# Three reorderings in a decoder layer: a row copy, a weight chunk and the first attention rows

## The chip, the cores and the metric

The kernel runs on the eight cores of one Trainium2 chip, one sequence of 128 tokens on each core; the cores don't speak to each other. The metric is the device time of the slowest core, in microseconds (us), the median of several executions.

## The reference

One decoder layer: three blocks, each with a layer norm ahead of it and a residual sum behind it. The first, a state-space mixer, is where most of the time goes:

```python
proj = jnp.einsum('bsd,ed->bse', x, in_proj_w)
gate = proj[..., :INTER]
hBC = proj[..., INTER:INTER + CONV_DIM]
dt = proj[..., INTER + CONV_DIM:]
...
hBC = jax.nn.silu(jnp.transpose(xc, (0, 2, 1)))
...
Y_diag = jnp.einsum('bzlhn,bzshn,bhzls,bzshp->bzlhp', Cc, Bc, L, xch)
...
g = y * jax.nn.silu(gate)
...
return jnp.einsum('bsi,oi->bso', out, out_proj_w)
```

Here hBC goes through a causal convolution of four taps, L is the exponential of differences of the cumulated dt * A, and g is scaled by the root mean square of its group before the last product. The second block is attention of the 128 tokens over a context and themselves (16 heads of 96, in four groups), the third a linear layer with a low-rank addition.

## The kernel before

Everything is in 32-bit floats, with 128 tokens on the partitions. The mixer's 8192 inner columns are cut into 16 chunks of 512 (NB = 16). For each step t there are a chunk "hs t" and a chunk "gate t" of the input projection and a chunk "out t" of the output projection, of 1 MB each. CHUNKS is the list of all weight chunks in the order of their loads: hs 0, B 0, C 0, hs 1, gate 0, hs 2, gate 1, hs 3, out 0, gate 2, hs 4, out 1 and so on. They go through a ring of six slots (RING, L341); a load waits until the chunk six places ahead of it in the list is used up.

From hs 3 and gate 2 on a weight chunk of a projection is split into a high part, rounded by ScalarE (`take`, L461), and a low part, the rest, subtracted by VectorE (`take_l`, L308). Three products (xh with high, xh with low at L945; xl with high at L951) then replace the slower full product. The out chunks are not split (out_sum at L945).

The order of work on each engine is written by hand; engines meet at semaphores. A step t runs as follows. TensorE projects hs t + 2 (`project`), ScalarE copies the result out of PSUM (`rows`, tile pre, L461), TensorE transposes it (`rows_transposed`, L916), ScalarE does the first tap of the convolution (`first_tap`, L509), VectorE the other three (`taps`, L764), ScalarE the silu (L516). TensorE transposes the result back (`hs_transposed`), ScalarE copies it to hsT, GpSimd scales it by dt (xch), and TensorE multiplies it by the decays (`mixed`, L1026). VectorE adds (ysum, L822) and multiplies by the gate (g, L827), TensorE transposes g (`g_transposed`, L916), VectorE weights it (gm, L784), and TensorE multiplies by the out chunk of the step before (`out_product`). The transposes of g in step t also wait until the taps of the next hs are done, since both use the same PSUM bank.

The decays are exponentials of differences that a product of seg_l and seg_r gives (`decay_logs`, L1016 and L1017). These two tiles hold the cumulated sums, which are stored to memory (cum_scratch) and read back in another layout, by DMAs that SyncE issues between the weight chunks: eight for seg_l (L370), two for the first quarter of seg_r (s_seg) and two of 48 KB each for the rest (s_seg2, L373). TensorE waits for s_seg2 at the head of step t = 0, ahead of the product `mixed(0)`; the data of the rest is used from step 2 on.

In the attention, for each group kv of four heads, VectorE copies the transposed probabilities (prT), takes the high part of wo kv + 1 (`take_h`), finds the maximum of the next scores (mx, L860) and their negative (nm, L862), takes the low part of wo kv + 1, and then divides the attention sums by the denominators (at, L887, "attention rows"). TensorE transposes these rows next, and then the probabilities of the next group, which ScalarE's exponentials (pr, L647) have made.

Of the kernel before, what the change touches and what calls it, by code (L numbers as in the profile page):

```python
# [22 lines left out]
NB = INTER // CH  # L23
# [23 lines left out]
def schedule():  # L47

    project, units, chunks = [], [], []

    def add(kind, i, unit):
        project.append((kind, i))
        chunks.append((kind, i))
        if unit:
            units.append((kind, i))

    for kind, i in START:
        add(kind, i, True)
    add("hs", 1, True)
    add("gate", 0, False)  # L60
    for t in range(NB):
        if t + 2 < NB:
            add("hs", t + 2, True)
        for kind, i in extra(t):
            add(kind, i, True)
        if t >= 1:
            chunks.append(("out", t - 1))
        if t + 1 < NB:
            add("gate", t + 1, False)
    chunks += [("out", NB - 1), ("wk", 0), ("wq", 0), ("wv", 0)]  # L70
    chunks += [("wq", kv) for kv in range(1, XKV)] + [("wo", kv) for kv in range(XKV)]
    chunks += [("lora", 0), ("ffn", 0)]
    return project, units, chunks
# [9 lines left out]
PROJECT, UNITS, CHUNKS = schedule()  # L83
# [26 lines left out]
def decoder_layer(nc, x_d, ctx_d, w_in, w_dt, conv_w, conv_b, dt_bias, a_log, d_skip, norm_w, w_out,  # L110
# [3 lines left out]
    with ExitStack() as ctx:  # L114
# [122 lines left out]
        s_cum, s_seg, s_seg2 = sem("cum_stored"), sem("first_seg_loaded"), sem("seg_loaded")  # L237
# [95 lines left out]
        @block.sync  # L333
        def _(sp):
            def chunk(n):
                kind, i = CHUNKS[n]
                if n >= RING:
                    for done_, value in freed(*CHUNKS[n - RING]):
                        sp.wait_ge(done_, value)
                data = w_in[first[kind] + i] if kind in first else src[kind][i] if kind in src else whole[kind]  # L340
                sp.dma_start(ring[:, n % RING, 0:chunk_cols(kind)], data).then_inc(s_w[n % RING], 16)  # L341

            first = {"gate": 0, "hs": NB, "B": 2 * NB, "C": 2 * NB + NBC}
            src = {"out": w_out, "wq": wq_d, "wo": wo_d}
            whole = {"wk": wk_d, "wv": wv_d, "lora": lora_d, "ffn": w_ffn}
            sp.dma_start(res[:, :], x_d).then_inc(s_x, 16)
            for tile, value in ((dtb, dt_bias), (al, a_log)):
                sp.dma_start(tile[:, :].rearrange("p (u k j) -> p u k j", k=4, j=4), value.rearrange("(k u j) o -> o u k j", k=4, j=4)).then_inc(s_par0, 16)
            sp.dma_start(wdt[:, :, :].rearrange("p k h -> p (k h)"), w_dt).then_inc(s_wdt, 16)
            chunk(0)  # L350
            chunk(1)
            for tile, value in ((cb, conv_b), (dsk, d_skip), (nw, norm_w)):
                sp.dma_start(tile[:, :], value).then_inc(s_par, 16)
            sp.dma_start(cw[:, :, :].rearrange("p t k -> p (t k)"), conv_w).then_inc(s_par, 16)
            for n in range(2, 5):
                chunk(n)

            sp.wait_ge(s_ch, 1)
            sp.dma_start(cum_d[0], cum_h[:, :].bitcast(F32)).then_inc(s_cum, 16)
            sp.wait_ge(s_dc, DT_OPS)  # L360
            sp.dma_start(cum_d[1], cum_l[:, :].bitcast(F32)).then_inc(s_cum, 16)
            chunk(5)
            sp.wait_ge(s_cum, 32)
            sp.wait_ge(s_quad, 6)
            byblock = cum_d.rearrange("r (u k j) l -> r k j u l", k=4, j=HB)
            byrow = cum_d.rearrange("r (u k j) l -> r k u (j l)", k=4, j=HB)
            for k in range(4):
                for r in range(2):
                    at0 = 32 * k + 2 + HB * r
                    sp.dma_start(seg_l[at0:at0 + HB, :, k, :].bitcast(F32), byblock[r, k]).then_inc(s_seg, 16)  # L370
            for us, done_ in ((slice(0, 1), s_seg), (slice(1, NB // 4), s_seg2)):
                for r in range(2):
                    sp.dma_start(seg_r[r:128:32, us, :].bitcast(F32), byrow[r, :, us, :]).then_inc(done_, 16)  # L373
            for n in range(6, len(CHUNKS)):
                chunk(n)
                if n == RING + 4:
                    sp.dma_start(cin[:, :], ctx_d).then_inc(s_ctx, 16)
                    sp.dma_start(lw[:, :], lora_w).then_inc(s_par2, 16)
            sp.wait_ge(s_res, NG)
            sp.dma_start(bias[:, :], bias_d).then_inc(s_bias, 16)  # L380
            for n, part in enumerate((slice(0, D // 2), slice(D // 2, D))):
                sp.wait_ge(s_yo, n + 1)
                sp.dma_start(out_d[:, part], yo[:, part]).then_inc(s_end, 16)
            sp.wait_ge(s_end, 32)
# [74 lines left out]
        def _(act):  # L459
# [3 lines left out]
            def take(kind, i):  # L463
                take_high(act, "act", copy, kind, i)
# [66 lines left out]
            def decays(b):  # L531
                act.wait_ge(s_diff, b + 1)
                if b >= DECAYS:
                    act.wait_ge(s_y, b - DECAYS + 1)
                nc.scalar.activation(decay[:, b % DECAYS].rearrange("p h l -> p (h l)"), DF[:, :], ACT.Exp).then_inc(s_exp, 1)  # L535
# [38 lines left out]
            for t in range(NB):  # L574
                late = burst(t)
                for b in late[:1]:
                    decays(b)
                take("hs", t + 3)
                if t + 2 < NB:
                    rows("hs", t + 2)  # L580
                for b in late[1:2]:
                    decays(b)
                for kind, i in extra(t + 1):
                    take(kind, i)
                if late and t + 2 < NB:
                    first_tap("hs", t + 2)
                for b in late[2:3] if t else []:
                    decays(b)
                if t < NB - 1:
                    take("out", t)  # L590
                if t == NB - 2:
                    act.wait_ge(s_cinT, 1)
                    copy(ch[:, :, :], tiles(T1[:, :]), s_ch2)
                    take("out", NB - 1)
                if t == NB - 1:
                    take("wk", 0)
                if not late and t + 2 < NB:
                    first_tap("hs", t + 2)
                if t == 0:
                    decays(late[2])  # L600
                    hs_rows(1)
                squares(t)
                for kind, i in extra(t):
                    rows(kind, i)
                for b in late[3:]:
                    decays(b)
                take("gate", t + 2)
                if t + 1 < NB:
                    if t:
                        hs_rows(t + 1)  # L610
                    gate(t + 1)
                for kind, i in extra(t - 1):
                    silu(kind, i)
                if t + 2 < NB:
                    silu("hs", t + 2)
                for kind, i in extra(t):
                    first_tap(kind, i)
# [66 lines left out]
        def _(dve):  # L684
# [25 lines left out]
            def take_l(kind, i):  # L710
                take_low(dve, tt, kind, i)
# [162 lines left out]
            for kv in range(XKV):  # L874
                dve.wait_ge(s_pT, kv + 1)
                if kv:
                    dve.wait_ge(s_av, kv)
                nc.vector.tensor_copy(prT[:, 0], tiles(T1[:, :])).then_inc(s_pTv, 1)
                if kv + 1 < XKV:
                    take_h("wo", kv + 1)  # L880
                    maximum(kv + 1)
                    take_l("wo", kv + 1)
                dve.wait_ge(s_av, kv + 1)
                dve.wait_ge(s_rd, kv + 1)
                if kv >= 2:
                    dve.wait_ge(s_atT, kv - 1)
                tt(at[:, kv % 2].rearrange("p (h c) -> p h c", h=XG), PJ[0][:, 0:XW].rearrange("p (h c) -> p h c", h=XG),  # L887
                   rden[:, kv, :].unsqueeze(2).broadcast_to([128, XG, XD]), ALU.mult).then_inc(s_at, 1)
                dve.wait_ge(s_ath, kv + 1)
                if kv >= 2:  # L890
                    dve.wait_ge(s_used, done("wo", kv - 2))
                tt(atl[:, kv % 2], tiles(T0[:, 0:XW]), ath[:, kv % 2].bitcast(F32), ALU.subtract).then_inc(s_atl, 1)
                if kv + 1 < XKV:
                    inverse(kv + 1)
# [429 lines left out]
```

## Time and profile before

| what | value |
|---|---|
| three runs | 323.32, 324.56, 324.64 us; median 324.56 |
| profiled execution | 323.32 us, span of its slowest core (5) 321.6 us |
| spans of the cores | 316.5 to 321.6 us |
| busy share of the span on core 5 | TensorE 93%, VectorE 75%, ScalarE 61%, GpSimd 23% |
| chain that ended last | TensorE 74%, ScalarE 9%, VectorE 6%, issue 5%, DMA 4% |
| DMA | 66.26 MB, mean 206 GB/s |

A span goes from a core's first to its last instruction. PE is TensorE's matmuls, DVE is VectorE, ACT is ScalarE, POOL is GpSimd, SPq is SyncE's queue of DMA issues. The chain is followed back from the last instruction, at each step to what released it. In a timeline row, "[2.88 <-ACT pre L461]" means that the engine stood 2.88 us and that ScalarE's write of pre released it. The column PEclk is TensorE's granted clock as a share of 2.4 GHz.

### The profile page before, as it was taken

The page shows a single profiled execution, that of the slowest core. Times are in us where ns is not written, and L with a number is a line of the kernel's source. Part 1 is how long each engine was busy: PE and PEld are TensorE (multiplying, and loading weights), DVE is VectorE, ACT ScalarE, POOL GpSimd, SP SyncE. Part 2 cuts the span into 40 slices and gives each one's busy share as a digit, 9 for nine tenths or more (in the row PEclk, how much of TensorE's full clock was granted, in tenths as well). Part 3 has the DMA queues.
Part 4 walks back from the last instruction along what each step waited for, and adds up shares of the span by engine and source line. Part 5 has one row for each costly group of instructions (what it writes and reads, how often), then busy time and mean ns, then how long its engine had stood idle before and what let it go on. Part 6 is the DMA issues. An engine that isn't in the chain of part 4 may idle for free.

```text
span 321.6 us, 4345 instructions; the slowest of 8 cores (316.5 to 321.6 us)
## 1 busy us (share of the span) xinstructions
PE 300.3 (93%) x1483; PEld 224.7 (70%) x1483; DVE 240.7 (75%) x441; ACT 197.5 (61%) x317; POOL 73.6 (23%) x70
## 2 busy tenths in 40 slices
PE   5899998699998989999899999999999999989986
PEld 4744576377777676668577786777776668978865
DVE  1179567949599979598989977789966756568654
ACT  3257759758785863969657686975462656454301
POOL 3700202023308130235042050323225210000004
PEclk9999999699999999999999999999999999999999
DMA  5995799546559595818295691946964429700000
GB/s 142 299 301 180 220 322 322 231 150 241 187 206 300 223 297 228 321 71 289 104 364 163 259 340 65 375 130 269 331 248 141 160 79 355 289 2 0 0 2 34
DMA packets 11558, 66.26 MB, mean 206 GB/s; under 512 B 1776, under 2 KB 2800, under 8 KB 4752
## 3 DMA queue, kind: packets, MB, share of 16 engines
q1 hardware_dynamic: 11536, 65.98, 58.0%
q8 instruction: 12, 0.20, 0.3%
q14 instruction: 10, 0.08, 0.1%
HBM read 65.58 MB, written 0.39 MB: 205 GB/s over the span
## 4 chain that ended last, share of the span: by engine, by line
PE 74%; ACT 9%; DVE 6%; issue 5%; DMA 4%; SPq 1%; POOL 0%; DVEq 0%; ACTq 0%; POOLq 0%
PE project L945 22%; PE out_sum L945 18%; PE project L951 8%; PE transposed L916 8%; PE mixed L1026 6%; ACT high L461 3%; PE decay_logs L1161 2%; DMA ring<-w_in_dram 2%; DVE bc L764 2%; PE decay_logs L1016 2%; PE project L1186 2%; PE decay_logs L1017 2%; DMA wdt<-w_dt_dram 1%; ACT bc L509 1%; ACT conv L516 1%
## 5 line engine op out<-in xcount | busy, mean ns | idle before, releaser
L308 DVE TENSOR_TENSOR low<-ring,high 128x2048 fp32r<-128x2048 f32 (+1 forms) x40 | 87.5, 2205 | 6.7 <-ACT high L461 3.5
L461 ACT ACTIVATE high<-ring 128x2048 fp32r<-128x2048 f32 (+1 forms) x35 | 64.1, 1833 | 5.4 <-DMA ring<-w_in_dram 5.4
L945 PE MATMUL out_sum<-ring,gm 128*128 128x512 f32 x128 | 60.0, 613 | 0.0
L945 PE MATMUL project<-high,xh 128*128 128x512 f32 (+1 forms) x140 | 56.6, 404 | 0.3 <-ACT xh L461 0.3
L431 POOL TENSOR_TENSOR xch<-hsT,dtT 128x512 f32<-128x512 f32 x16 | 19.8, 1239 | 158.1 <-ACT hsT L461 158.1
L945 PE MATMUL project<-low,xh 128*128 128x512 f32 (+1 forms) x140 | 54.0, 386 | 0.0
L764 DVE SCALAR_TENSOR_TENSOR conv<-transposed,cw,conv 128x127 f32<-128x127 f32 (+2 forms) x192 | 50.6, 339 | 4.5 <-ACT conv L509 4.5
L945 PEld LDWEIGHTS out_sum<-ring,gm 128*128 128x128 f32 x128 | 24.4, 198 | 24.8 <-issue 24.4
L951 PE MATMUL project<-high,xl 128*128 128x512 f32 (+1 forms) x140 | 37.0, 386 | 0.0
L1026 PEld LDWEIGHTS mixed<-xch,decay 128*128 128x128 f32 x256 | 30.8, 192 | 1.5 <-issue 0.5
L509 ACT ACTIVATE conv<-transposed,cb,cw 128x128 f32<-128x128 f32 x64 | 24.1, 458 | 12.4 <-PE transposed L916 12.4
L1026 PE MATMUL mixed<-xch,decay 128*128 128x64 f32 x256 | 30.3, 271 | 0.0
L951 PEld LDWEIGHTS project<-high,xl 128*128 128x128 f32 x140 | 26.1, 189 | 5.4
L945 PEld LDWEIGHTS project<-high,xh 128*128 128x128 f32 x140 | 26.4, 189 | 4.6 <-ACT xh L461 0.5
L945 PEld LDWEIGHTS project<-low,xh 128*128 128x128 f32 x140 | 26.4, 189 | 4.2
L784 DVE TENSOR_TENSOR gm<-transposed,nw 128x512 f32<-128x512 f32 x16 | 11.0, 689 | 22.0 <-PE transposed L916 22.0
L945 PE MATMUL project<-ring,xT 128*128 128x512 f32 x56 | 25.6, 594 | 0.0
L397 POOL TENSOR_TENSOR gr<-gv,half 128x1 f32<-128x1 f32 x8 | 19.8, 2481 | 24.4 <-DVE gv L791 24.1
L539 ACT ACTIVATE ysum<-g 128x512 f32<-128x512 f32 x16 | 10.2, 635 | 22.8 <-DVE g L827 22.8
L777 DVE TENSOR_TENSOR decay<-decay,cbm 128x1024 f32<-128x1024 f32 x16 | 21.0, 1310 | 1.9 <-ACT decay L535 1.7
L535 ACT ACTIVATE decay<-decay_logs 128x1024 f32<-128x1024 f32 x16 | 16.4, 1027 | 8.7 <-PE decay_logs L1017 8.7
L435 POOL TENSOR_TENSOR dhs<-hsT,dsk 128x512 f32<-128x512 f32 x16 | 21.7, 1355 | 0.0
(165 smaller groups left out, 419.2 us busy)
## 6 DMA issues: line engine op xcount, KB each, us to landing
ring<-w_in_dram SPq DMA_DIRECT2D x36, 1024.0 KB, 10.6
ring<-w_out_dram SPq DMA_DIRECT2D x16, 1024.0 KB, 8.0
ring<-wq_dram SPq DMA_DIRECT2D x4, 768.0 KB, 5.9
ring<-wo_dram SPq DMA_DIRECT2D x4, 768.0 KB, 8.6
ring<-w_ffn_dram SPq DMA_DIRECT2D x1, 1024.0 KB, 6.6
ring<-wk_dram SPq DMA_DIRECT2D x1, 768.0 KB, 4.3
ring<-wv_dram SPq DMA_DIRECT2D x1, 768.0 KB, 4.2
ring<-lora_dram SPq DMA_DIRECT2D x1, 512.0 KB, 6.6
```

Source lines behind the costliest of these rows:

```text
L308: subtract(lo, raw, hi.bitcast(F32), ALU.subtract).then_inc(s_low, 1)
L397: pool.tensor_tensor(dst, src, half[:, :], ALU.pow).then_inc(done, 1)
L431: pool.tensor_tensor(xch[:, t % 2].rearrange("p (h c) -> p h c", h=HB), rows, dtT[:, heads].unsqueeze(2).broadcast_to([128, HB, HP]), ALU. ...
L435: pool.tensor_tensor(dhs[:, :].rearrange("p (h c) -> p h c", h=HB), rows, dsk[:, heads].unsqueeze(2).broadcast_to([128, HB, HP]), ALU.mult ...
L461: nc.scalar.activation(dst, src, ACT.Copy, **kw).then_inc(done, 1)
L509: nc.scalar.activation(unit_out(kind, i)[:, c, :], unit_bank(kind, i)[:, c * S:(c + 1) * S], ACT.Identity, scale=cw[:, tile + c, TAPS - 1: ...
L764: stt(dst[:, c, back:S], src[:, c * S:(c + 1) * S - back], cw[:, tile + c, tap:tap + 1], dst[:, c, back:S], ALU.mult, ALU.add).then_inc(s_ ...
L777: tt(m, m, cbm[:, b // BPG:b // BPG + 1, :].broadcast_to([128, HB, S]), ALU.mult).then_inc(s_m, 1)
L916: ins = nc.tensor.transpose(dst[0:src.shape[1], c * S:(c + 1) * S], src, ident[:, :])
L945: ins = mm(dst, x, w, start=start and k == 0, stop=stop and not lows and k == len(terms) - 1)
L951: ins = mm(dst, x, w, start=False, stop=stop and k == len(lows) - 1)
L1026: ins = mm(Y[:, h * HP:(h + 1) * HP], decay[:, t % DECAYS, h, :], xch[:, t % 2, h * HP:(h + 1) * HP], start=True, stop=True)
```

## The change

Three pieces of work change their place in the hand-written order of an engine. No instruction is added or removed.

On SyncE, the load of the chunk of gate 1 (number 6 in the list) is issued ahead of the last two reloads of seg_r, no longer behind them. On ScalarE, in step t = 1 only, the copy of the rows of hs 3 goes ahead of the rounding of hs 4 (`take("hs", t + 3)`). On VectorE, in the attention group kv = 0 only, the low part of wo 1 goes behind the attention rows.

```diff
             for us, done_ in ((slice(0, 1), s_seg), (slice(1, NB // 4), s_seg2)):
+                if done_ is s_seg2:
+                    chunk(6)
                 for r in range(2):
                     sp.dma_start(seg_r[r:128:32, us, :].bitcast(F32), byrow[r, :, us, :]).then_inc(done_, 16)
-            for n in range(6, len(CHUNKS)):
+            for n in range(7, len(CHUNKS)):
                 chunk(n)
...
                 for b in late[:1]:
                     decays(b)
+                if t == 1:
+                    rows("hs", 3)
                 take("hs", t + 3)
-                if t + 2 < NB:
+                if t != 1 and t + 2 < NB:
                     rows("hs", t + 2)
...
                 if kv + 1 < XKV:
                     take_h("wo", kv + 1)
                     maximum(kv + 1)
-                    take_l("wo", kv + 1)
+                    if kv:
+                        take_l("wo", kv + 1)
...
                    rden[:, kv, :].unsqueeze(2).broadcast_to([128, XG, XD]), ALU.mult).then_inc(s_at, 1)
+                if kv == 0:
+                    take_l("wo", 1)
                 dve.wait_ge(s_ath, kv + 1)
```

## Rows read from the trace of the kernel before

**Rows 1.** Spans and mean granted clock by core.
```profile
core 0: 320.9 us, clock 0.995
...
core 5: 321.6 us, clock 0.989
```

**Rows 2.** Chain that ended last, core 5: start us, us, what.
```profile
45.27 1.73 PE mixed L1026 x16
...
57.25 1.80 ACT high L461
59.05 0.50 ACT pre L461
59.59 1.11 PE transposed L916 x4
60.71 5.69 PE out_sum L945 x8
...
66.83 1.87 PE project L945 x8
68.70 0.94 PE project L951 x4
...
77.88 3.43 PE out_sum L945 x8
```

**Rows 3.** Stages of core 5: us, busy by engine, PEclk, DMA share, GB/s.
```profile
58.00:65.00 7.00, 5.41 (x10) 2.83 (x11) 6.92 (x14) 5.30 (x9) 0.00 (x0) 0.52 0.43 172
...
284.00:290.00 6.00, 4.54 (x37) 4.21 (x36) 4.63 (x8) 3.61 (x11) 0.00 (x0) 1.00 0.01 3
```

**Rows 4.** Timeline of TensorE, core 5: start, us, instruction, [idle before].
```profile
59.59 1.11 PE L916 MATMUL transposed<-ident,pre 128*128 128x128 f32 x4 [2.88 <-ACT pre L461]
...
284.57 1.92 PE L1186 MATMUL project<-v,prT 128*128 128x96 f32 x16
287.95 0.55 PE L916 MATMUL transposed<-ident,at 128*128 128x128 f32 x3 [1.46 <-DVE at L887]
288.33 0.60 PE L1174 MATMUL transposed<-ident,pr 128*128 128x128 f32 x4
```

**Rows 5.** Timeline of TensorE, core 6.
```profile
38.18 1.96 PE L945 MATMUL project<-ring,xT 128*128 128x512 f32 x4 [1.26 <-DMA ring<-w_in_dram]
```

**Rows 6.** Timeline of VectorE, core 5.
```profile
56.76 4.62 DVE L308 TENSOR_TENSOR low<-ring,high 128x2048 fp32r<-128x2048 f32 x2
...
62.62 3.15 DVE L764 SCALAR_TENSOR_TENSOR conv<-transposed,cw,conv 128x127 f32<-128x127 f32 x12
...
285.67 1.76 DVE L308 TENSOR_TENSOR low<-ring,high 128x1536 fp32r<-128x1536 f32 x1
287.34 0.55 DVE L887 TENSOR_TENSOR at<-project,rden 128x384 f32<-128x384 f32 x1
...
291.13 1.23 DVE L860 TENSOR_REDUCE mx<-decay_logs 128x4 f32<-128x1024 f32 x1
```

**Rows 7.** Chain that ended last, core 0.
```profile
60.79 5.13 PE out_sum L945 x8
...
69.16 0.44 PE transposed L916 x4
```

**Rows 8.** Timeline of VectorE, core 0.
```profile
63.16 3.16 DVE L764 SCALAR_TENSOR_TENSOR conv<-transposed,cw,conv 128x127 f32<-128x127 f32 x12
```

**Rows 9.** Timeline of ScalarE, core 5.
```profile
101.47 1.91 ACT L461 ACTIVATE high<-ring 128x2048 fp32r<-128x2048 f32 x1 [2.61 <-DMA ring<-w_in_dram]
...
287.51 0.21 ACT L647 ACTIVATION_READ_ACCUMULATOR pr<-decay_logs,nm 128x1 f32 x1
```

**Rows 10.** SyncE's DMA issues, timeline of core 5.
```profile
30.38 2.27 SPq L373 DMA_DIRECT2D seg_r<-cum_scratch  x4
32.69 0.93 SPq L341 DMA_DIRECT2D ring<-w_in_dram  x2
```

**Rows 11.** DMA issues of core 5, 32.6 to 33.0: count, KB, us to landing.
```profile
ring<-w_in_dram SPq DMA_DIRECT2D x1, 1024.0 KB, 7.0
```

## The prediction

> **What bounds the kernel now.** I read the spans of the cores first, since the time is that of the slowest: core 5 (321.6 us) ends it, core 0 is 0.7 us behind [rows 1]. The profiled execution took 323.32 us, so 1.7 us lie around the span. The other two runs shown took 324.56 and 324.64; I make the sum against 323.32 and carry the difference over to the median, 324.56.
>
> Then the page's share of engines and the chain that ended last: TensorE is busy 93% of the span and holds 74% of the chain, so an edit pays only where TensorE waits on something. Three places matter, one for each edit. In step t = 1 the chain leaves TensorE: ScalarE rounds the high part of hs 4 (1.80), copies the rows of hs 3 (0.50), and only then TensorE transposes them and multiplies the out chunk [rows 2]. That out product has eight matmuls and takes 5.69 us at 60.71 and 3.43 at 77.88 [rows 2]. The reason is in the stage table: from 58 to 65 the granted clock averages 0.52, so nearly all of it is at 1.2 GHz of the two levels 1.2 and 2.4 [rows 3]. Before it fell TensorE had stood 2.88 us for those rows [rows 4]; all eight cores show such a pause (2.87 or 2.88) and the fall. In the attention, group kv = 0, TensorE stands 1.46 us for the attention rows while VectorE makes a low part first [rows 4]. At the start core 6 waits 1.26 us for the chunk of gate 1 [rows 5]; core 1 and core 3 show 0.83 at that place, cores 0, 2, 4, 5 and 7 none.
>
> **Rows of hs 3 ahead of the high part of hs 4.** No work is added or removed; two instructions change places on ScalarE. The copy waits for the projection of hs 3, for older transposes and for its buffer, all long past at 57.25, so it starts there and not at 59.05: 1.80 us earlier, ending at about 57.75 [rows 2]. TensorE's pause shrinks from 2.88 to about 1.1.
>
> What is late next? TensorE from 57.8: transposes (1.11 at most), out product 3.43 at full clock, transposes 0.44, projection of gate 2 1.87 + 0.94 [rows 2, 7]. That is 7.8, so TensorE reaches the transposes of g at 65.6 at the latest, where it came at 69.64 (68.70 + 0.94). But these also wait for VectorE's taps of hs 3. VectorE makes the low part of hs 4 second in the pair at 56.76, straight behind ScalarE's high part; then come the sum, the gating product and the taps from 62.62 to 65.77 [rows 6]. The high part now comes 0.50 later, since the copy stands ahead of it, and so does all this: taps end at about 66.3. With 0.1 for the handover (an estimate from the 0.04 between the copy's end and the transposes) TensorE starts them at 66.4, and loses some 0.2 more by starting from a standstill. So core 5 gains 69.64 - 66.4 - 0.2 = 3.0 us: the cover of the later high part is gone, and a new TensorE wait of 0.8 to 1.3 us on VectorE stands there.
>
> The same on core 0, where the fall of the clock was shorter (out product 5.13): taps ended at 66.32, so now 66.8, handover 66.9, instead of 69.16 [rows 7, 8]: 2.3 less 0.2 = 2.0 to 2.1 us. The same sum on the others gives 3.3 on cores 2 and 4, 2.0 on 1, 3 and 7, 1.8 on 6. After it, ScalarE goes on earlier by as much (its exponentials of step 2 follow these taps), and loads are issued when TensorE frees ring slots, so they move along.
>
> The clock is the unknown here: does it stay up after 1.1 us, and after the new wait? The nearest row that speaks is the 1.46 us pause in the attention, in a stretch that keeps 1.00 [rows 3, 4]; above it stands 2.88 with a fall. Both new pauses lie nearer the first, so I take no fall. If it fell at the old place as before, the path above is longer by 5.69 - 3.43 = 2.3 on core 5 and 1.7 on core 0 [rows 2, 7], of which the new wait covers 0.8 to 1.3: gain left about 1.6 on both.
>
> **First attention rows ahead of a low part.** VectorE runs the low part of wo 1 from 285.67 to 287.34, then the rows; the attention product ended at 286.49 (284.57 + 1.92) [rows 4, 6]. With the order changed the rows start at 286.52, 0.8 earlier, and TensorE transposes them at 287.15. Behind them the transposes of the next probabilities wait for ScalarE's exponentials, which end at 287.72: start at 287.8 instead of 288.33, so 0.55 is left [rows 4, 9]. The low part now ends at 288.7, and VectorE's next links follow it: low part of the attention, reciprocal, copy, high part of wo 2, maximum. I get the maximum (291.13 before) at 290.75 [rows 6], so from there the group moves by 0.4, and the rows of kv = 1, made behind it, hold TensorE to the same 0.4. The low part of wo 1 is read only two groups later, near 299. Taken: 0.4; ends 0 (the maximum takes all back) and 0.8 (nothing else late).
>
> **Chunk of gate 1 ahead of the last reloads.** The four reloads of the rows take SyncE 2.27 us from 30.38, the chunk follows at 32.69 and lands 7.0 later [rows 10, 11]. Two of the four now stand behind it: issue 1.15 earlier, landing near 38.5 on core 5. Hs 3 and all behind it on SyncE are issued when they were. On cores 1, 3 and 6 this removes 0.8 to 1.2 us of waiting. On cores 0 and 5, which set the time, TensorE did not wait there: worth 0. Its cost would be the reloads' lateness: TensorE needs them ahead of the mixed product at 45.27 [rows 2], or 6.8 after the chunk's new landing. The row cannot show when they land (bound below by their issue, 0.5 later than now; above by the need), and I take it hidden.
>
> The Trainium skill speaks against this move (DMA: Bandwidth & Descriptors, section Queues, rings and completion order): descriptors on one engine are consumed in ring order, so the 96 KB of reloads stand behind a megabyte. By that they come after the chunk, near 39, still 6 us before their need, and the sum stays; it is why the rival below has a chance at all.
>
> **Sum.** Core 0: 320.9 - 2.0 - 0.4 = 318.5. Core 5: 321.6 - 3.0 - 0.4 = 318.2. Core 0 becomes the slowest, 3.1 under the present end. That is 320.2 for the profiled execution and 321.4 for the median.
>
> **Rivals.**
> *The clock falls all the same.* At the old place the gain of the slow cores is 1.6 + 0.4 = 2.0, time 322.5. At the new wait for the taps a fall would cost what it costs now, 1.7 to 2.3, out of 3.1: 323.3 to 323.8. For it: that wait follows the other pause closely. Against it: dense matmuls lie between them, and 1.46 us leave the clock up.
> *Loads take the gain back.* On core 5 ScalarE waits 2.61 us at 101.47 for a chunk [rows 9]. If loads ended by the memory's pace and not by their issue, an earlier TensorE would only wait longer there, by 1 to 2 us: 322.5 to 323.5. Against it: from 58 to 65 the DMA share is 0.43 [rows 3], the ring is full and the queue stands still, so there is room.
> *The copy does not start earlier,* held by a wait that I overlooked: then only the 0.4 is left, 324.2. All its releasers are past by the trace.
> *Slower: the reloads come late.* Every core's TensorE waits for them ahead of the first mixed product, though their data is used steps later. It costs nothing until they land 6.8 us after the chunk, and decides from about 11.5 us after it (6.8, the 3.1 gained, and 1.6 for the bound): time 327.7 at 13 us. Against it: a whole megabyte needs 7.0 [rows 11].
> *More:* the early chunk also brings the later loads forward on the slow cores, or less is lost at the handovers: 320.2.
>
> **How the numbers follow.** A measurement of this kernel tells about 0.5%, 1.6 us, from no change: faster means under 322.9. Chances: forecast 0.60 (its own range 320.5 to 322.4), clock at the old place 0.08, clock at the new wait 0.10, loads 0.10, no earlier copy 0.04, reloads late 0.03, more 0.05. Faster: the forecast but for 0.02, half to most of the clock and load cases (0.14 of 0.28), and more: 0.77. Slower 0.03, the rest 0.20 within. The range 319.8 to 323.5 takes in the old-place fall, the loads and the extra gain, and leaves out the late reloads, the copy that does not move and the dear half of the new fall.
>
> **What would show it.** Right: TensorE's pause ahead of the rows of hs 3 is near 1.1; the out product behind it takes 3.4; a new wait of about 1 us on the taps stands ahead of the transposes of g; the pause at the first attention rows is near 0.65, the next exponentials' transposes 0.55 earlier and the group behind 0.4; gate 1's wait on the early cores is gone; core 0 or 5 ends it near 318.4. Wrong: a granted clock of 0.5 anywhere between 55 and 75, a longer load wait at 100, or a TensorE wait ahead of the first mixed product.

## The result, and the profile after

The changed kernel takes 322.28 us in the median of 15 runs, beside 323.94 for the kernel before on the same chip: the ratio is 0.9932 [0.9905, 0.9958], or 2.2 us less (1.4 to 3.1). The forecast was 3.1 less, 321.4 us. In a second comparison the same kernel gave 0.9874 [0.9824, 0.9924], 4.1 us less. (In some executions the cores of one die run at a lower clock and end some 16 us later; ratios and mean spans here leave those cores out, the two medians above do not.) The profiled execution took 320.5 us, against 323.32.

The time is that of the slowest of eight cores, and which core that is varies. So I also read the mean span of all cores over all runs: 318.5 to 318.8 us for the kernel before in four comparisons, 316.5 for the changed one in the first. A difference of two such means is known to about 0.5 us.

Spans and clocks by core, after (columns as in [rows 1]):

```profile
core 0: 318.5 us, clock 0.984
...
core 2: 318.8 us, clock 1.000
...
core 5: 316.5 us, clock 0.995
core 6: 312.8 us, clock 1.000
```

Core 5, which ended it before [rows 1], is 5.1 us shorter, core 0 2.4. Core 2 ends it now, 1.8 us shorter than the 320.6 it took before; its start was slower. Timeline of TensorE on core 2, which answers to [rows 4]:

```profile
58.68 0.66 PE L923 MATMUL transposed<-ident,pre 128*128 128x128 f32 x4 [1.08 <-ACT pre L463]
59.17 3.60 PE L952 MATMUL out_sum<-ring,gm 128*128 128x512 f32 x8
...
67.30 0.63 PE L923 MATMUL transposed<-ident,g 128*128 128x128 f32 x4 [1.28 <-DVE conv L768]
...
282.24 1.92 PE L1193 MATMUL project<-v,prT 128*128 128x96 f32 x16
284.81 0.55 PE L923 MATMUL transposed<-ident,at 128*128 128x128 f32 x3 [0.65 <-DVE at L892]
285.45 0.66 PE L1181 MATMUL transposed<-ident,pr 128*128 128x128 f32 x4
```

On core 5 before, the same view had the out product as

```profile
60.50 5.89 PE L945 MATMUL out_sum<-ring,gm 128*128 128x512 f32 x8
```

The pause ahead of the rows of hs 3 is 1.08 us and no longer 2.88 [rows 4]; the out product behind it takes 3.60, where it took 5.89 (the 5.69 of [rows 2] counts it from the end of the transposes); the new wait for VectorE's taps stands ahead of the transposes of g. In the attention the rows come after 0.65 us, and the transposes of the next probabilities begin 3.21 us after the product's start, where it was 3.76. The stages of [rows 3], now on core 2, show the granted clock:

```profile
58.00:65.00 7.00, 6.32 (x25) 4.00 (x26) 6.44 (x8) 4.71 (x10) 0.00 (x0) 1.00 0.11 43
284.00:290.00 6.00, 5.26 (x38) 4.66 (x37) 5.77 (x9) 2.70 (x10) 0.00 (x0) 1.00 0.01 3
```

Full clock from 58 to 65, where it was 0.52. VectorE on core 2, timeline (compare [rows 6]):

```profile
57.65 2.28 DVE L308 TENSOR_TENSOR low<-ring,high 128x2048 fp32r<-128x2048 f32 x1
60.46 2.29 DVE L308 TENSOR_TENSOR low<-ring,high 128x2048 fp32r<-128x2048 f32 x1 [0.53 <-ACT high L463]
...
64.00 3.15 DVE L768 SCALAR_TENSOR_TENSOR conv<-transposed,cw,conv 128x127 f32<-128x127 f32 x12
...
284.20 0.56 DVE L892 TENSOR_TENSOR at<-project,rden 128x384 f32<-128x384 f32 x1 [0.77 <-PE project L1193]
284.67 1.75 DVE L308 TENSOR_TENSOR low<-ring,high 128x1536 fp32r<-128x1536 f32 x1
...
288.33 1.22 DVE L864 TENSOR_REDUCE mx<-decay_logs 128x4 f32<-128x1024 f32 x1
```

and ScalarE there:

```profile
58.04 0.59 ACT L463 ACTIVATE pre<-project 128x512 f32<-128x512 f32 x1
58.51 1.91 ACT L463 ACTIVATE high<-ring 128x2048 fp32r<-128x2048 f32 x1
```

The copy stands first; VectorE waits 0.53 for the later high part, and the taps end at 67.15, just ahead of the transposes of g. The maximum of the scores comes 6.09 us after the attention product's start; before it was 6.56 (291.13 - 284.57, [rows 4, 6]).

One wait was not in the forecast. At the start, ahead of the first decay logs, core 3 shows:

```profile
34.85 0.50 PE L1023 MATMUL decay_logs<-future,ident_r 128*128 128x512 f32 x1 [1.68 <-DMA seg_r<-cum_scratch]
```

These are the first reloads (s_seg: ten of 16 KB), which SyncE issues ahead of the moved chunk. Cores 1, 5 and 7 wait there too (1.28, 1.03, 0.60); in the kernel before the longest such wait was 0.17.

By stages, worked out from TensorE's instructions on each core:

| core | 0 | 1 | 2 | 3 | 4 | 5 | 6 | 7 |
|---|---|---|---|---|---|---|---|---|
| first mixed product to the end of the transposes of g in step 1, before | 23.95 | 23.94 | 25.25 | 23.96 | 25.18 | 24.97 | 23.72 | 23.95 |
| after | 21.93 | 21.93 | 21.93 | 21.94 | 21.92 | 21.94 | 21.93 | 21.92 |
| forecast gain | 2.0 | 2.0 | 3.3 | 2.0 | 3.3 | 3.0 | 1.8 | 2.0 |
| measured gain | 2.02 | 2.01 | 3.32 | 2.02 | 3.26 | 3.03 | 1.79 | 2.03 |
| attention, before | 23.48 | 23.47 | 23.49 | 23.48 | 23.49 | 23.48 | 23.48 | 23.48 |
| after | 22.98 | 23.00 | 22.98 | 22.98 | 22.98 | 23.00 | 23.00 | 22.99 |

Nothing is given back later: from there to the transposes of g of step 7 the cores take 91.68 us in the mean, 91.88 before, and the stages behind are equal to about 0.1. What varies is the start: in the two profiles a core takes 11.1 to 15.0 us to its first projection, and from there 19.5 to 22.6 to the first decay logs.

### The profile page after: what moved, and what is told of

Read it like the earlier page. It is cut to its first block, busy times and chain, and to the rows that moved or that the text cites. A ratio compares the mean times of both kernels' runs of the same rounds, so it can differ in the third digit from the quotient of the medians.

```text
span 318.8 us, 4345 instructions; the slowest of 8 cores (312.8 to 318.8 us)
## 1 busy us (share of the span) xinstructions
PE 300.2 (94%) x1483; PEld 224.5 (70%) x1483; DVE 241.2 (76%) x441; ACT 197.1 (62%) x317; POOL 72.5 (23%) x70
## 4 chain that ended last, share of the span: by engine, by line
PE 66%; DVE 11%; ACT 10%; issue 6%; DMA 5%; SPq 1%; POOL 0%; DVEq 0%; ACTq 0%; POOLq 0%
PE project L952 20%; PE out_sum L952 14%; PE transposed L923 7%; PE project L958 7%; PE mixed L1033 5%; DMA ring<-w_in_dram 4%; DVE low L308 3%; ACT high L463 3%; PE decay_logs L1168 2%; DVE conv L768 2%; DVE bc L768 2%; PE project L1193 2%; PE decay_logs L1023 2%; PE decay_logs L1024 2%; ACT bc L511 1%
## 5 line engine op out<-in xcount | busy, mean ns | idle before, releaser
L952 PE MATMUL out_sum<-ring,gm 128*128 128x512 f32 x128 | 57.7, 593 | 0.0
L433 POOL TENSOR_TENSOR xch<-hsT,dtT 128x512 f32<-128x512 f32 x16 | 18.7, 1169 | 159.3 <-ACT hsT L463 159.3
L952 PEld LDWEIGHTS out_sum<-ring,gm 128*128 128x128 f32 x128 | 23.4, 190 | 23.4 <-issue 23.0
L952 PE MATMUL project<-ring,xT 128*128 128x512 f32 x56 | 27.0, 621 | 0.0
```

The source lines that it names most:

```text
L433: pool.tensor_tensor(xch[:, t % 2].rearrange("p (h c) -> p h c", h=HB), rows, dtT[:, heads].unsqueeze(2).broadcast_to([128, HB, HP]), ALU. ...
L952: ins = mm(dst, x, w, start=start and k == 0, stop=stop and not lows and k == len(terms) - 1)
```

## The experiments

The theory: the row copy gives 2 to 3 us, mostly by keeping the clock up; the attention rows 0.5; the chunk of gate 1 nothing. The rivals: the gain is the earlier copy and not the clock; the chunk costs what it saves or more; the new wait for the taps is a floor that can't be lowered. In the table, mean spans are set against those of the kernel before on the same chip.

| kernel | ratio [interval] | mean span less, us |
|---|---|---|
| the change | 0.9932 [0.9905, 0.9958] | 2.2 (against 318.7, from the other comparisons) |
| chunk alone (gate_only) | 0.9998 [0.9957, 1.0039] | 0.2 |
| rows alone (rows_only) | 0.9956 [0.9917, 0.9994] | 2.0 |
| attention alone (attn_only) | 0.9985 [0.9948, 1.0023] | 0.8 |
| all but the chunk (no_gate) | 0.9909 [0.9880, 0.9937] | 3.1 |
| before, pause filled (filled) | 0.9963 [0.9931, 0.9995] | 1.9 |
| hs 4 split later (low_late) | 0.9888 [0.9855, 0.9921] | 4.2 |
| the same without the chunk (low_late_no_gate) | 0.9878 [0.9837, 0.9918] | 4.0 |
| chunk ahead of all reloads (gate_first) | 0.9955 [0.9903, 1.0008] | 0.9 |
| copy earlier still (early) | 0.9851 [0.9805, 0.9897] | 5.0 |
| the same with the chunk (early_gate) | 0.9913 [0.9881, 0.9945] | 4.5 |
| the change, again (after_again) | 0.9874 [0.9824, 0.9924] | 3.2 |
| all but the chunk, again (no_gate_again) | 0.9919 [0.9879, 0.9960] | 2.7 |

**Each part alone.** Each kernel has one hunk of the diff, no_gate the last two.

> The chunk of gate 1 alone is moved. Theory: it removes TensorE's wait for that chunk (0.8 to 1.3 us on the cores that have it, the early ones) and gives some of it back, since the first reloads land later behind a busier queue, so TensorE waits for seg_r ahead of the first decay logs, by 0.5 to 1.7 us on some cores; from the first decay logs to the first mixed product no core takes over 10.5 us; time within 0.3% of before. Rival: the wait for seg_r in the trace of after comes of that execution's late stores of the cumulated sums and not of the move; then no more cores than before show it (one, 0.17 us), and the time is 0 to 0.3% lower.

> The copy of the rows of hs 3 alone is moved. Theory: TensorE's pause is 1.08 and not 2.88, the clock keeps 1.00, and from the first mixed product to the end of the transposes of g 1 every core takes 21.9 us (23.7 to 25.3 before); time 0.6 to 0.8% lower, nearly all of what the whole change gains. Rival: the loads take some of it back by 110 us, and the time is under 0.4% lower.

> The first attention rows alone are moved. Theory: the attention from its first product to its last transposes takes 22.98 us and not 23.48 on every core, 0.15% of the time. Rival: 23.48 as before, the gain of the first group is a matter of the other two moves.

> The whole change without the move of the chunk of gate 1. Theory (the move gives back what it brings): as fast as the whole change within 0.2%; the cores that start early wait 0.8 to 1.3 us for the chunk, and none waits over 0.3 us for seg_r. Rival: the move is worth something on the slowest core; then this kernel is 0.2 to 0.4% slower than the whole change, ratio to before near 0.996. Second rival: the move costs; then it is faster, ratio near 0.990.

Rows alone: the stage takes 21.91 to 21.94 us on five cores. On cores 4, 5 and 6 the clock fell, which was not expected, and there it takes 22.12 to 22.16. TensorE on core 4 of rows_only:

```profile
54.13 0.92 PE L918 MATMUL transposed<-ident,pre 128*128 128x128 f32 x4 [1.07 <-ACT pre L461]
54.84 5.07 PE L947 MATMUL out_sum<-ring,gm 128*128 128x512 f32 x8
...
62.99 0.60 PE L918 MATMUL transposed<-ident,g 128*128 128x128 f32 x4
```

The ratio, 0.9956, shows less gain than the 0.6 to 0.8% expected, though its interval reaches them. Attention alone: the attention takes 22.99 to 23.00. Each edit does its part of the table above without the others, and the mean spans say the same (2.0 and 0.8 make 2.8; together 3.1, all to within 0.5). The chunk alone changes nothing that can be measured. No core waits for gate 1 any more, and cores 1, 5 and 7 wait 1.0 to 2.7 us for the first reloads. The 2.70 of core 7 is more than was expected, and the clock fell behind it: from the first decay logs to the first mixed product that core takes 11.7 us, where at most 10.5 was expected.

**Clock or earlier copy?** In gate_only the order around the rows is that of before. TensorE's timeline on core 0, where the clock did not fall, as on core 6:

```profile
57.29 0.66 PE L918 MATMUL transposed<-ident,pre 128*128 128x128 f32 x4 [2.87 <-ACT pre L463]
57.78 3.60 PE L947 MATMUL out_sum<-ring,gm 128*128 128x512 f32 x8
```

The stage 56 to 63 there (columns as in [rows 3]):

```profile
56.00:63.00 7.00, 5.71 (x22) 3.53 (x23) 6.93 (x15) 5.31 (x10) 0.00 (x0) 1.00 0.53 171
```

Its stage took 22.26 us, against 23.61 to 24.42 on the six cores whose clock fell. To make the case on all cores, I filled the pause of the kernel before with ten small products that nothing reads, ahead of the rows:

```diff
         mixed(t)
+        if t == 1:
+            for _ in range(10):
+                mm(OUT[:, 0:S], ident[:, :], ident[:, :], start=True, stop=True)
```

> The order of before; ten small products, whose result is not used, run on TensorE in its pause ahead of the rows of hs 3 (some 2.4 us of the 2.88). Theory (the clock is most of the price of that pause): the clock keeps 1.00, the out product takes 3.4 us and not 5.1 to 6.0, and from the first mixed product to the end of the transposes of g 1 every core takes 22.2 to 22.5 us, against 23.7 to 25.3 before and 21.9 with the rows moved; time 0.4 to 0.7% lower. Rival (the out product is slow for its chunk or for VectorE's copies, not for the pause): 23.7 to 25.3 as before and no gain.

TensorE on core 5:

```profile
57.32 2.45 PE L1106 MATMUL out_sum<-ident 128*128 128x128 f32 x20
60.38 0.66 PE L916 MATMUL transposed<-ident,pre 128*128 128x128 f32 x4 [0.60 <-ACT pre L461]
60.87 3.60 PE L945 MATMUL out_sum<-ring,gm 128*128 128x512 f32 x8
```

and the stage 56 to 63:

```profile
56.00:63.00 7.00, 6.40 (x43) 5.03 (x43) 6.91 (x6) 5.82 (x9) 0.00 (x0) 1.00 0.45 172
```

The clock stays at full level, and the stage takes 22.22 to 22.26 us on all eight cores, although the rows come as late as before. So without the fall the old order takes 22.2; the change's 21.9 is only 0.3 less. The time agrees, if a little under what was expected: ratio 0.9963, and 1.9 us of mean span for products that do no work.

But the stage in all profiles of the two orders shows that the gain is not the clock's alone:

| stage, us | clock fell | clock stayed up |
|---|---|---|
| copy behind the high part | 23.61 to 25.25 (21 cores) | 22.22 to 22.26 (11 cores, 8 of them in filled) |
| copy ahead of it | 22.12 to 22.16 (8 cores) | 21.91 to 21.94 (40 cores) |

Either remedy alone takes away all but 0.2 to 0.3 of what both together gain: the clock kept up in the old order, or the copy moved with the clock falling all the same. So the gain can't be split into a part of the clock and a part of the earlier copy.

**Is the wait for the taps a floor?** The taps wait because VectorE makes the low part of hs 4 ahead of them, and that for ScalarE's high part. In low_late both halves of that split go further back, first on ScalarE, behind the first tap, then on VectorE, behind the taps:

```diff
                 if t == 1:
                     rows("hs", 3)
-                take("hs", t + 3)
-                if t != 1 and t + 2 < NB:
-                    rows("hs", t + 2)
+                if t != 1:
+                    take("hs", t + 3)
+                    if t + 2 < NB:
+                        rows("hs", t + 2)
...
                 if not late and t + 2 < NB:
                     first_tap("hs", t + 2)
+                if t == 1:
+                    take("hs", 4)
...
-                take_l("hs", t + 3)
+                if t != 1:
+                    take_l("hs", t + 3)
...
                     taps("hs", t + 2)
+                if t == 1:
+                    take_l("hs", 4)
```

> The whole change, and in step 1 the high part of hs 4 goes behind the first taps on ScalarE and its low part behind the taps on VectorE. Theory (the low part ahead of the taps is what TensorE now waits for, 1.28 us): that wait is gone, the stage up to the transposes of g 1 takes 20.4 to 20.8 us and not 21.9, and the next wait, for the low part of hs 4 itself, is under 0.5 us; time 0.3 to 0.4% under the whole change. Rival: the low part comes too late for the projection of hs 4, TensorE waits over 1 us there, and nothing is gained.

> The same as the kernel with the late low part, and the chunk of gate 1 back behind the reloads. Theory (the move of the chunk trades its own wait for one on the first reloads): no core waits over 0.6 us for seg_r, some wait 0.8 to 1.6 us for the chunk, and the time is equal to or up to 0.3% under that of the kernel with the move. Rival (the move is worth its wait): 0.2 to 0.4% slower than with it.

The wait is gone on all cores, and no wait for the low part of hs 4 shows in its place. The stage takes 20.44 to 20.46 us on eleven of the two kernels' sixteen cores, 1.5 less than in the change, 20.89 on one, which waits 0.40 for an earlier row copy, and 22.14 or 22.15 on four, where the clock fell. Of the waits at the start the expectation of low_late_no_gate missed both: without the move core 5 waits 1.57 for the first reloads, and only core 1 waits for gate 1, 0.59. TensorE on core 0 of low_late:

```profile
55.48 0.81 PE L929 MATMUL transposed<-ident,pre 128*128 128x128 f32 x4 [1.07 <-ACT pre L463]
56.09 5.18 PE L958 MATMUL out_sum<-ring,gm 128*128 128x512 f32 x8
```

The stage 56 to 60 there:

```profile
56.00:60.00 4.00, 4.00 (x8) 1.81 (x7) 3.96 (x11) 3.67 (x6) 0.00 (x0) 0.59 0.41 143
```

and TensorE on core 1:

```profile
55.77 0.66 PE L929 MATMUL transposed<-ident,pre 128*128 128x128 f32 x4 [1.07 <-ACT pre L463]
56.26 3.60 PE L958 MATMUL out_sum<-ring,gm 128*128 128x512 f32 x8
```

The same pause of 1.07 us is followed by the full clock on one core and by half of it on another. The fall costs 22.14 - 20.45 = 1.7 us here, where nothing covers it. In the order of the change it costs 0.2 (22.12 to 22.16, against 21.93), since the wait of 1.28 for the taps takes up the rest.

**A shorter pause.** In early the copy goes one instruction further ahead, behind the silu of gate 1 in step 0, and the chunk is at its old place; early_gate moves the chunk as well. Against low_late_no_gate:

```diff
                     gate(t + 1)
+                    if t == 0:
+                        rows("hs", 3)
...
                 if t + 2 < NB:
                     silu("hs", t + 2)
...
-                if t == 1:
-                    rows("hs", 3)
```

> The kernel with the late low part and without the move of the chunk of gate 1; the copy of the rows of hs 3 goes one instruction further ahead, in front of the silu of hs 2. Theory (the pause ahead of the rows sets both the wait and the clock): the pause is 0.5 to 0.6 us and not 1.08, no core's clock falls between 50 and 70 us, and the stage up to the transposes of g 1 takes 19.8 to 20.1 us on every core; time 0.15 to 0.3% under the kernel with the late low part, 1.2 to 1.5% under before. Rival: the silu of hs 2 or the taps now come late, and the stage stays at 20.4 or above.

> The same with the chunk of gate 1 moved ahead of the last reloads, as in the whole change. Theory (the move is worth nothing on the cores that set the time): within 0.2% of the kernel without it; no wait for the chunk of gate 1 over 0.3 us on at least seven cores, and waits for seg_r of 0.4 to 2 us on one to three. Rival: 0.2 to 0.4% apart, one way or the other.

TensorE on core 0 of early:

```profile
55.07 0.66 PE L927 MATMUL transposed<-ident,pre 128*128 128x128 f32 x4 [0.55 <-ACT pre L461]
55.56 3.60 PE L956 MATMUL out_sum<-ring,gm 128*128 128x512 f32 x8
```

The pause is 0.55 to 0.57 us on all sixteen cores, the clock stays up on all sixteen, and the stage takes 19.91 to 19.96, 0.5 less again. This is the best version found: ratio 0.9851, and 5.0 us less mean span. Early_gate, expected within 0.2% of it, came out at 0.9913.

Over all profiled kernels, the clock fell between 50 and 70 us on 21 of 24 cores with a pause of 2.86 to 2.88, on 12 of 64 with one of 1.07 to 1.09, and on 0 of 24 with one of 0.55 to 0.60.

That is the count of one place. Between 95 and 125 us the clock fell on 10 of the 112 cores, each time behind another pause, of 1.03 to 1.26 us. Three of them are in early_gate, where a late load held up a rounding on ScalarE and with it the row copy behind. Core 5:

```profile
98.86 0.90 PE L929 MATMUL transposed<-ident,pre 128*128 128x128 f32 x4 [1.13 <-ACT pre L463]
```

These three take 94.2 to 94.4 us from the transposes of g of step 1 to those of step 7, the other five 91.4 to 92.0. So part of what early_gate lost against early in the profiled executions was lost there.

**What the chunk does.** To see what a chunk ahead of the reloads can cost, gate_first issues it ahead of all of them:

```diff
             chunk(5)
+            chunk(6)
             sp.wait_ge(s_cum, 32)
...
-                if done_ is s_seg2:
-                    chunk(6)
```

> The whole change with the chunk of gate 1 moved still further, ahead of all reloads. If a core's own chunk ahead of its reloads delays them (ring order), the first reloads land behind the chunk: all cores wait for seg_r ahead of the first decay logs, 1 to 3 us, and the time is 0.3 to 0.9% above the whole change. If only traffic at the same time does, the chunk is over by then: waits of at most 0.5 us, and the time is equal to or under the whole change's.

Core 4, TensorE:

```profile
35.68 0.80 PE L1022 MATMUL decay_logs<-future,ident_r 128*128 128x512 f32 x1 [2.64 <-DMA seg_r<-cum_scratch]
```

On all eight cores the first reloads land behind the chunk (by 0.25 to 2.98 us), though they hold only 16 KB each, and TensorE waits for them on six, 0.4 to 2.6 us, where all eight and 1 to 3 us were expected. The mean span is 0.9 less than before, where the change has 2.2 to 3.2. This is the rival of late reloads, made to happen. It agrees with the Trainium skill (DMA: Bandwidth & Descriptors, section Queues, rings and completion order), by which one DMA engine's descriptors are consumed in the order of the ring. Such a wait can cost the clock as well: of the eight cores of gate_first, early_gate and gate_only that waited 2.06 us or more, the clock fell behind the wait on five, and these take 11.5 to 11.9 us from the first decay logs to the first mixed product, the other three 10.2.

The last pair sets the change beside no_gate on one chip.

> The changed kernel as it is, beside the next one on the same chip: the pair asks what the move of the chunk of gate 1 is worth. If the move delays the first reloads on some cores (0.6 to 2.7 us of waiting ahead of the first decay logs, seen on 3 to 4 cores of 8 where the chunk is moved) and this reaches the slowest core, this kernel is 0.5 to 1 us slower than the next one, in the time and in the mean span of all cores. If the move is worth nothing, the two agree within 0.5 us, at 0.991 to 0.994 of the kernel before. The stage from the first mixed product to the transposes of g of step 1 is 21.9 us, or 22.1 to 22.2 where the clock fell; the attention 23.0.

> The changed kernel with the chunk of gate 1 put back behind the reloads. If the move costs: 0.989 to 0.992 of the kernel before, no or hardly any wait for the first reloads, and a wait of about 1 us for the chunk of gate 1 on some cores, which costs less because those cores are early. If it is worth nothing: the same ratio as the kernel beside it, and the odd and even cores' mean spans agree with its within 0.5 us.

This time the change is the faster of the two by mean span, 315.4 against 315.9, after early_gate had come out slower than early by as much, and after no_gate (0.9909) had come out ahead of the change in its first comparison. TensorE on core 5 of after_again, and on core 1 of no_gate_again:

```profile
34.17 0.50 PE L1023 MATMUL decay_logs<-future,ident_r 128*128 128x512 f32 x1 [1.28 <-DMA seg_r<-cum_scratch]
```

```profile
39.80 1.96 PE L950 MATMUL project<-ring,xT 128*128 128x512 f32 x4 [0.82 <-DMA ring<-w_in_dram]
```

The four pairs with and without the move on one chip (before and gate_only, low_late_no_gate and low_late, early and early_gate, no_gate_again and after_again) give 0.2, 0.2, -0.5 and 0.5 us of gain, a mean of 0.1. The profiles show what stands on either side. Without the move (64 cores in eight profiles) TensorE waits for gate 1 on 16 cores, 0.35 to 1.66 us, and 0.5 us or more for the first reloads on 7. With it (40 cores in five profiles) these are 0 and 13. In means over the cores, the wait for gate 1 is 0.21 us without the move and nothing with it, the wait for the first reloads 0.16 without and 0.52 with it. One wait is exchanged for another, as far as means tell that spread from 0.06 to 0.93 by profile with the move and from 0 to 0.50 without.

## Why the prediction came out as it did

**Rows of hs 3.** The links of this part held: the pause near 1.1 (1.08), a copy ahead of the high part, a wait of 0.8 to 1.3 on the taps (1.28), the out product at full clock (3.60 in the timeline, where the later step of the chain's 3.43 also takes 3.60), and the gain of each core to within 0.05 us. It held because the sum was bound at VectorE's taps and not at ScalarE's 1.80, and because the old end of the path was taken from the trace with the slow out product in it. What I had not put a figure to is that keeping the clock up would by itself have brought nearly all of the gain; filled shows it.

**The clock.** "I take no fall" came true on all sixteen cores profiled of this kernel, which was luck in part, as it is no property of the order: kernels that put the copy in the same place, with the same pause, show the fall on 12 of 64 cores in all, these sixteen included. The argument by nearness to the 1.46 us row of the attention was too weak: 1.07 is followed by either level. The price of a fall at the old place was too high: the forecast left 1.6 of core 5's gain of 3.0, so 1.4 lost, where 0.2 is lost. I had taken 2.3 from a fall behind a pause of 2.88; behind 1.07 the out product loses 5.18 - 3.60 = 1.6, of which the wait for the taps covers nearly all. (In the rival of a fall at the new wait, 321.4 and 1.7 to 2.3 make 323.1 to 323.7, and not 323.3 to 323.8.)

**Attention rows.** Pause 0.65 and transposes 0.55 earlier, as worked out; the group gains 0.50 and not 0.4. The mis-sized term is the maximum, which came 0.47 earlier (6.56 - 6.09) where I counted 0.38.

**Chunk of gate 1.** Worth 0, as said, and the last reloads stay hidden: they land 2.4 to 9.9 us ahead of the first mixed product on all 40 cores with the move (6.9 to 11.9 before). They come behind the chunk, as taken, on 38 of the 40, by 1.1 to 2.8 us; on two they land 0.2 and 0.4 ahead of it, so the order of issue is not strictly that of landing. The step that failed is "Its cost would be the reloads' lateness", which looked only at the two that now stand behind the chunk. The wait that came is for the other two, ahead of it in SyncE's order; the forecast named neither that wait nor its size, though it stands ahead of the first mixed product, where the prediction's own list of signs would have any wait speak against it. It cancels the waits of 0.8 to 1.2 that the move removes, which I had counted as a gain on early cores. Why reloads issued ahead of the chunk land later was not settled (below).

**Loads.** The rival that loads take the gain back fell: in the change the rest of the mixer takes as long as before, and the gain stays to the end. Load waits near 100 us do show in other profiles, as in early_gate.

**The sum.** The stages give 1.8 to 3.3 and 0.5 on every core, a mean of 2.4 + 0.5 = 2.9; the forecast of 3.1 lies at the edge of the first measurement (1.4 to 3.1) and inside the second (2.5 to 5.7). The place where the sum was unsafe is its last step, "Core 0 becomes the slowest": core 2 did in one profile and core 5 in the other. The slowest core was each time one of the two that reached the first mixed product last, and that point varies from 41.2 to 46.2 us in the first profile of the change, by more than the change is worth.

## What to carry to other kernels

When a group of matmuls takes half as long again or more behind a pause (here 5.89 us and not 3.60), cost the pause with the clock in it, and then look at how much of that cost the next wait covers: a fall that is covered is cheap, and removing the cover (low_late) makes the same fall dear. A pause like this one can be cured by moving the work that ends it, or, as in filled, by small products that fill it; here either was worth nearly as much as both. Where the slowest of several cores is set by chance at the start, sum the change on all cores by stages and compare their means; two such stages here repeat to 0.05 us where the clock stays up, while the time of one execution varies by 3 us.

## What was not expected of the hardware

A pause of TensorE of only 1.07 to 1.09 us was followed by 1.2 GHz on 12 of 64 cores, and one of 2.87 or 2.88 left the clock at 2.4 GHz on 3 of 24. A fall cost 1.7 us uncovered. In the first profile of the change the first reloads land 2.0 us after the last of them is issued on the even cores, and 2.9 to 3.8 after it on the odd ones, though what stands ahead of them on SyncE's queue is unchanged; without the move most cores show 1.9 to 2.2, some up to 3.9. Whether a neighbour's transfers are the cause was not tried.
